# fp32 features and weights on two 64-row strips in six stages of a ten-stage network, three-part bf16 kept in four

## What was changed

In `tok`, `l1`, `ffn1`, `causal`, `ffn2` and `ffn3` the features and the weights stay fp32. VectorE writes the tokens twice side by side (`twice`), 4 fp32 transposes turn them, so that the features lie on partitions 0 to 63 and again on 64 to 127, and half a tile is copied by ScalarE and half by VectorE. A product is one fp32 matmul of 64 contraction rows; where two products follow one another, the second uses the other 64-row strip (`j`). `sparse`, `ffn0`, `l2` and `l3` keep the three bf16 parts. Only their weights (1092 columns) are still split before the first turn; the others are loaded straight into `w_two`. GpSimd writes fp32 tokens for `tok` twice instead of their parts.

```diff
+PART_STAGES = ("sparse", "ffn0", "l2", "l3")
-CHUNK = 1024
+CHUNK = PARTS_N // 2
...
+        def features_by(pe, o, w, xt, j):
+            return pe.matmul(o, w[strip64(j)], xt[strip64(j), :], start=True, stop=True)
+
+        def tokens_by(pe, o, xt, t, w, j=0):
+            r = strip64(j)
+            return pe.matmul(o, xt[r, t * P:(t + 1) * P], w[r], start=True, stop=True)
...
             def turn_features(st, L, src):
-                for s in range(3):
+                if st in PART_STAGES:
...
+                else:
                     for t in range(NT):
-                        two = L.ahead[:, s, src * NT + t, :] if st == "tok" else \
-                            L.parts[:, t, 2 * s:2 * s + 2, :].rearrange("p a d -> p (a d)")
-                        mm = pe.transpose(ps[:, s * 512 + t * P:s * 512 + (t + 1) * P], two, identb[:, :])
+                        twice = L.ahead[:, src * NT + t, :, :] if st == "tok" else L.twice[:, t, :, :]
+                        c = 512 * (t // 2) + P * (t % 2)
+                        mm = pe.transpose(ps[:, c:c + P], twice.rearrange("p a d -> p (a d)"), W("ident"))
...
             def project(st, L, what, src, w, tiles=2):
                 for j in range(tiles):
-                    mm = mm3(pe, ps[:, j * 512:(j + 1) * 512], SW(*w[j]), L.xt[src])
+                    o = ps[:, j * 512:(j + 1) * 512]
+                    if st in PART_STAGES:
+                        mm = mm3(pe, o, SP(*w[j]), L.xt_parts)
+                    else:
+                        mm = features_by(pe, o, SW(*w[j]), L.xt[src], j)
...
                 def first(c):                                   # ffn2
-                    mm3(pe, ps[0:b - a, 0:512], SW("f2_w1", a, b), L.xt[0])
-                    mm3(pe, ps[0:b - a, 512:1024], SW("f2_w3", a, b), L.xt[0]).then_inc(...)
+                    features_by(pe, ps[0:b - a, 0:512], SW("f2_w1", a, b), L.xt[0], 0)
+                    features_by(pe, ps[0:b - a, 512:1024], SW("f2_w3", a, b), L.xt[0], 1).then_inc(...)
...
             def features(st, L, srcs=1):                        # ScalarE
-                if st != "tok":
+                if st in PART_STAGES:
                     act.activation(L.parts[:, :, 1:5:3, :], L.parts[:, :, 0:1, :].broadcast_to([P, NT, 2, 64]), ACT.Copy)
...
+                        copy(L.xt[src][:, 0:256], ps[:, 0:256]).then_inc(*pair.free(st, L.n, "turn", src))
...
-            def split_tokens(st, L):                            # VectorE
+            def tokens_done(st, L):
+                if st in PART_STAGES:
...
+                else:
+                    dve.tensor_copy(L.twice, x32.unsqueeze(2).broadcast_to([P, NT, 2, 64])).then_inc(*tokens_ready.inc(st, L.n))
...
-            for c in range(-(-CHIP_N // CHUNK)):                # VectorE, before the first turn
+            for c in range(2):
                 start(dve.tensor_copy(p1, f))
-                start(dve.tensor_tensor(y, f, p1, ALU.subtract), *(("free", c + 2) if c + 2 < -(-CHIP_N // CHUNK) else ()))
+                start(dve.tensor_tensor(y, f, p1, ALU.subtract))
...
                for other in lanes:                             # VectorE, sparse
-                    dve.wait_ge(*ahead_ready.at(other.n))
```

More of the change, by code:

```diff
@@ L56 @@
     ("c_q", 512), ("c_k", 512), ("c_qs", 512), ("c_ks", 512),
-    ("t_v", 64), ("a_in", 128), ("f0_s1", 64), ("f0_g", 4), ("l1_v", 64), ("f1_g", 8),
-    ("l2_q", 64), ("l2_k", 64), ("l2_v", 64), ("c_v", 32), ("f2_g", 8), ("l3_q", 64), ("l3_k", 64), ("l3_v", 64), ("f3_g", 16),
-    ("f0_e1", 512), ("f1_w1", 1024), ("f2_w1", 16 * ROWS2), ("f2_w3", 16 * ROWS2), ("f3_w1", 2048),
+    ("t_v", 64), ("l1_v", 64), ("f1_g", 8), ("c_v", 32), ("f2_g", 8), ("f3_g", 16),
+    ("f1_w1", 1024), ("f2_w1", 16 * ROWS2), ("f2_w3", 16 * ROWS2), ("f3_w1", 2048),
+    ("a_in", 128), ("f0_s1", 64), ("f0_g", 4), ("f0_e1", 512),
+    ("l2_q", 64), ("l2_k", 64), ("l2_v", 64), ("l3_q", 64), ("l3_k", 64), ("l3_v", 64),
 ]
@@ L94 @@
 WHOLE_AT, WHOLE_N = offsets(WHOLE)
-CHIP_AT, CHIP_N = offsets([(name, PACKED.get(name, n)) for name, n in SPLIT])
+IN_PARTS = [(name, n) for name, n in SPLIT if SPLIT_AT[name][0] >= SPLIT_AT["a_in"][0]]
+CHIP_AT, CHIP_N = offsets([(name, PACKED.get(name, n)) for name, n in SPLIT if (name, n) not in IN_PARTS])
+PARTS_AT, PARTS_N = offsets(IN_PARTS)
 BIAS_AT, BIAS_N = offsets(BIASROW)
@@ L309, in audio_tower @@
         whole = sb("whole", [P, KEPT])
-        w_ab = sb("w_ab", [P, CHIP_N], BF16)
-        w_ca = sb("w_ca", [P, CHIP_N], BF16)
+        w_two = sb("w_two", [P, CHIP_N])
+        w_ab = sb("w_ab", [P, PARTS_N], BF16)
+        w_ca = sb("w_ca", [P, PARTS_N], BF16)
         bias_p = sb("bias_p", [64, 3, 192], BF16)
@@ L347, in SW, with SP @@
             at, n = CHIP_AT[name]
+            return w_two[:, at + a:at + (n if b is None else b)]
+        def SP(name, a=0, b=None):
+            at, n = PARTS_AT[name]
             b = n if b is None else b
@@ L360, in __init__ @@
                 self.stat = sb(f"stat_{n}", [P, 4, 12])
-                self.xt0 = sb(f"xt0_{n}", [P, 3, 512], BF16)
+                xt = sb(f"xt_{n}", [P, 768])
+                self.xt_parts = xt[:, :].bitcast(BF16).rearrange("p (a c) -> p a c", a=3)
                 self.v64 = sb(f"v64_{n}", [P, NT, 65])
@@ L368, in __init__ @@
                 ahead = sb(f"ahead_{n}", [P, 2304])
-                self.ahead = ahead[:, :].bitcast(BF16).rearrange("p (s t c) -> p s t c", s=3, t=12)
                 self.ahead_sq = ahead[:, 0:768].rearrange("p (t d) -> p t d", t=12)
-                self.x = ahead[:, 768:1536].rearrange("p (t d) -> p t d", t=12)
+                self.ahead = ahead[:, 0:1536].rearrange("p (t a d) -> p t a d", t=12, a=2)
+                self.x = ahead[:, 1536:2304].rearrange("p (t d) -> p t d", t=12)
                 self.ahead_stat = sb(f"ahead_stat_{n}", [P, 4, 12])
@@ L384, in __init__ @@
                 self.parts = part(0, 768, BF16).rearrange("p (t a d) -> p t a d", t=NT, a=6)
+                self.twice = part(0, 512).rearrange("p (t a d) -> p t a d", t=NT, a=2)
                 self.sq = part(4864, 256).rearrange("p (t d) -> p t d", t=NT)
@@ L393, in __init__ @@
                 self.xo_part = [part(4736 + 32 * a, 64, BF16) for a in (0, 2)] + [part(5120, 64, BF16)]
-                self.xt = [self.xt0[:, :, :]] + [rows[:, 768 * k:768 * k + 768].bitcast(BF16).rearrange("p (a c) -> p a c", a=3)
-                                                 for k in range(2)]
+                self.xt = [xt[:, 0:512]] + [rows[:, 512 * k:512 * k + 512] for k in range(2)]
         prob_t = sb("prob_t", [P, 4096])
@@ L413, in audio_tower @@
         bias_t = prod[0:64, 0:192]
-        ahead_left = prod[:, 192:960].rearrange("p (t d) -> p t d", t=12)
         def start_signal(name):
@@ L422, in audio_tower @@
         placed = semaphore("placed")
-        packed = [semaphore("packed0"), semaphore("packed1")]
+        weights = semaphore("weights")
         set_v = start_signal("set_v")
@@ L455, in audio_tower @@
         part1_copied = signal("part1_copied")
-        parts_ready = signal("parts_ready")
+        tokens_ready = signal("tokens_ready")
         ahead_ready = signal("ahead_ready")
@@ L488, in mm3t, with strip64 @@
             return pe.matmul(o, xt[:, 2, c], ca, start=False, stop=True)
+        def strip64(j):
+            return slice(64 * j, 64 * j + 64)
+        def features_by(pe, o, w, xt, j):
[3 more added lines that the diff above has]
+            return pe.matmul(o, xt[r, t * P:(t + 1) * P], w[r], start=True, stop=True)
         ATT = {
@@ L557, in _ @@
             pe.wait_ge(scan_loaded, 16)
+            pe.wait_ge(weights, 16 * 21)
             for L in lanes:
@@ L563, in turn_features @@
                 n = L.n
+                if st in PART_STAGES:
+                    pe.wait_ge(*part1_copied.at(st, n))
                 if st != "tok":
-                    pe.wait_ge(*part1_copied.at(st, n))
-                    pe.wait_ge(*parts_ready.at(st, n))
-                ps = pair.take(pe, st, n, "turn", src)[:].bitcast(BF16)
-                for s in range(3):
+                    pe.wait_ge(*tokens_ready.at(st, n))
+                ps = pair.take(pe, st, n, "turn", src)
+                if st in PART_STAGES:
+                    for s in range(3):
+                        for t in range(NT):
+                            two = L.parts[:, t, 2 * s:2 * s + 2, :].rearrange("p a d -> p (a d)")
+                            mm = pe.transpose(ps[:].bitcast(BF16)[:, s * 512 + t * P:s * 512 + (t + 1) * P], two, identb[:, :])
+                else:
                     for t in range(NT):
-                        two = L.ahead[:, s, src * NT + t, :] if st == "tok" else \
-                            L.parts[:, t, 2 * s:2 * s + 2, :].rearrange("p a d -> p (a d)")
-                        mm = pe.transpose(ps[:, s * 512 + t * P:s * 512 + (t + 1) * P], two, identb[:, :])
```

(97 more changed lines are left out.)

## What the kernel has to compute

```python
h = tok(x)                       # cross attention, 8 heads, two sources; q, k, v are 64x64 products
h = h + sparse(layernorm(h))     # 64->128 product, top 30% of tokens, conv and scan
h = h + ffn0(layernorm(h))       # shared MLP and 4 experts, top 2
h = h + l1(layernorm(h))         # attention, 8 heads, the own token masked
h = h + ffn1(layernorm(h))       # 8 experts: gelu(xn @ W1[e]) @ W2[e], top 2
h = h + l2(layernorm(h))         # attention, softmax over the queries
h = h + ffn2(layernorm(h))       # causal attention, then 8 experts: silu(f @ w1) * (f @ w3)
h = h + l3(layernorm(h))         # attention, one head
h = h + ffn3(layernorm(h))       # 16 experts: relu(x @ w1[e] + b1[e]) @ w2[e], top 2
```

## Where the time went without the edit

| | before |
|---|---|
| time, median of 3 runs | 5952.82 us (5952.27 to 5956.86) |
| the profiled execution: own time, span | 5955.21 us, 5953.3 us |
| PE busy | 4468.1 us, 75% |
| PEld (weight loads, overlap PE) | 2040.0 us, 34% |
| DVE busy | 3540.8 us, 59% |
| ACT busy | 2174.3 us, 37% |
| POOL busy | 735.3 us, 12% |
| chain that ended last | PE 65%, DVE 25%, ACT 4%, issue 4% |
| mean granted TensorE clock | 0.824 of full speed |

### Profiler output for the unedited kernel

One profiled execution on the slowest core, in us unless ns is written; L12 is line 12 of the kernel. 1 busy time (PEld: TensorE's weight loads), 2 busy tenths in 40 slices (PEclk: granted clock), 3 DMA queues, 4 the chain that ended last, 5 costly groups with the idle time before them and its releaser, 6 DMA issues.

```text
span 5953.3 us, 71281 instructions
## 1 busy us (share of the span) xinstructions
PE 4468.1 (75%) x26656; PEld 2040.0 (34%) x26656; DVE 3540.8 (59%) x9109; ACT 2174.3 (37%) x3859; POOL 735.3 (12%) x778
## 2 busy tenths in 40 slices
PE   1867788768777688776787777867778677896777
PEld 0333333333333333333333333333333333333343
DVE  5665556655567555665556555666456665575655
ACT  1524235332343334432343423434234342352423
POOL 4210022000210003000030000310003100031000
PEclk9978789778888788886888868888789786897878
DMA  4000000000000000000000000000000000000000
GB/s 87 1 1 1 1 8 1 1 1 1 8 1 1 1 1 8 1 1 1 1 8 1 1 1 1 8 1 1 1 1 8 1 1 1 1 8 1 1 1 2
DMA packets 51310, 25.17 MB, mean 4 GB/s; under 512 B 45451, under 2 KB 49803, under 8 KB 50827
## 3 DMA queue, kind: packets, MB, share of 16 engines
q1 hardware_dynamic: 50955, 20.44, 1.6%
HBM read 16.02 MB, written 4.42 MB: 3 GB/s over the span
## 4 chain that ended last, share of the span: by engine, by line
PE 65%; DVE 25%; ACT 4%; issue 4%; DMA 1%; POOL 0%; SPq 0%; DVEq 0%
PE pair L665 9%; PE heads_bank L688 7%; PE pair L637 7%; PE pair L478 5%; PE pair L479 4%; PE pair L480 4%; PE pair L572 4%; DVE mc_t L1628 4%; PE heads_bank L895 2%; PE pair L933 2%; PE turned_bank L665 2%; PE heads_bank L1015 2%; PE pair L814 2%; DVE arena L1864 2%; PE heads_bank L897 1%
## 5 line engine op out<-in xcount | busy, mean ns | idle before, releaser
L1628 DVE TENSOR_REDUCE mc_t<-pair 128x1 f32<-128x512 f32 (+3 forms) x1504 | 925.6, 657 | 357.5 <-PE pair L637 252.9
L1088 ACT ACTIVATE prob_t<-pair 128x512 f32<-128x512 f32 (+3 forms) x1528 | 800.8, 575 | 739.1 <-PE pair L665 416.1
L637 PE MATMUL pair<-arena 32*128 32x512 f32 (+3 forms) x3008 | 1014.9, 666 | 12.2 <-DVE prod L1986 11.3
L665 PE MATMUL pair<-q_t,arena 32*128 32x512 f32 (+3 forms) x3056 | 949.2, 630 | 0.0
L1309 POOL TENSOR_TENSOR stat<-stat,minus_half 128x4 f32<-128x4 f32 x208 | 224.6, 1082 | 4988.9 <-DVE stat L1573 4887.9
L572 PE MATMUL pair<-identb,arena 128*128 128x128 bf16 x1728 | 207.1, 308 | 668.0 <-ACT arena L1067 647.4
L688 PE MATMUL heads_bank<-prob_t,arena 128*9 128x512 f32 (+4 forms) x3584 | 455.3, 580 | 22.3 <-ACT prob_t L1088 16.8
L1767 DVE TENSOR_TENSOR arena<-arena,pair 128x1024 f32<-128x1024 f32 (+1 forms) x304 | 348.0, 1188 | 196.4 <-PE pair L814 195.1
L478 PE MATMUL pair<-xt,w_ab 128*128 128x512 bf16 (+2 forms) x1040 | 439.0, 422 | 11.0 <-ACT arena L1124 6.2
L479 PE MATMUL pair<-xt,w_ab 128*128 128x512 bf16 (+2 forms) x1040 | 432.5, 416 | 0.0
L480 PE MATMUL pair<-xt,w_ca 128*128 128x512 bf16 (+2 forms) x1040 | 427.9, 411 | 0.0
(11 more groups left out here) (359 smaller groups left out, 7328.0 us busy)
## 6 DMA issues: line engine op xcount, KB each, us to landing
ahead<-in_x SPq DMA_DIRECT2D x18, 384.0 KB, 3.8
prob_t<-in_split SPq DMA_DIRECT2D x6, 512.0 KB, 3.5
skew<-prob_t SPq DMA_DIRECT2D x1, 2264.0 KB, 26.4
whole<-in_whole SPq DMA_DIRECT2D x1, 2099.0 KB, 7.8
out<-rows SPq DMA_DIRECT2D x16, 128.0 KB, 2.0
scan_t<-skew SPq DMA_DIRECT2D x1, 1224.0 KB, 6.6
rope<-in_whole SPq DMA_DIRECT2D x8, 64.0 KB, 2.8
prob_t<-in_split SPq DMA_DIRECT2D x16, 32.0 KB, 2.2
```

The costliest lines, as they stand in the source:

```text
L637: mm = pe.matmul(ps[:, 0:cols], q[strip(h), it * P:(it + 1) * P], k[strip(h), 0:cols], start=True, stop=st != "causal")
L665: mm = pe.matmul(ps[:, c0:512], k[strip(h), jt * P:(jt + 1) * P], q[strip(h), c0:512], start=True, stop=st != "causal")
L1088: act.activation(pb, ps, ACT.Exp, scale=0.25 if st == "causal" else 1.0).then_inc(*pair.free(st, i, "e", jt, h))
L1628: dve.tensor_reduce(neg, ps, AX.X, ALU.max, negate=True).then_inc(*pair.free(st, i, "m", it, h))
```

## On the chip

The edit saved 3.1% of the run time.

| | before | after |
|---|---|---|
| time, median | 5954.84 us (4 runs) | 5773.61 us (4 runs, 5773.37 to 5776.33) |
| ratio, 95% interval | 1 | 0.9692 (0.9675 to 0.9709) |
| the profiled execution's span | 5953.3 us | 5771.9 us |
| first transposes of the first turn start at | 133.0 us | 78.6 us |
| PE busy, instructions | 4468.1 us, x26656 | 4429.2 us, x24088 |

Of the 181.4 us between the spans, 54.4 are gained before the first turn and 127.0 in the eight turns. TensorE lost a tenth of its matmuls and is hardly less busy, and its mean granted clock is lower.

What follows compares the result with a forecast made beforehand. Bounds: VectorE's weight split before the first turn, then the chain through stage heads and TensorE. 5953 - 55 - 8 x 29 = 5666 us; with some taken back for the clock, forecast 5690 us, range 5600 to 5800.

Steps and rivals of the forecast that it cites:

- Setup: Before the first turn: VectorE's weight split needs about 15 to 20 us instead of 74, some 55 us gained once.
- The strips: Large products in the turns: an fp32 pair on two 64-row strips about 0.9 us, 0.4 less; about 15 us a turn.
- The heads: Stage heads: one copy, shorter gap, four transposes, smaller PSUM copies; 2.3 us each for five, 3 for tok, 14 a turn.
- The clock: Whole kernel: clock stays low longer when TensorE has less to do; some gain taken back, 5666 to 5690 us.
- The way to the slower side: Large products: fp32 strips don't overlap, a pair costs 1.72 us, about 5985 us; chance of slower by over 0.2% 0.04.

## Looking back

### Why the prediction was right in direction and range, and 84 us too far

The kernel was forecast at 5690 us, with a range of 5600 to 5800; it took 5773.61 us.

- **The cause of the gain.** The kernels with parts undone form a ladder of spans. From the kernel before (5953.3 us) to the one with the new setup and heads and every product as bf16 (5835.8 us) it is 117.5 us: 54.6 of setup and 62.9 in the turns, from the heads. Large products on two strips on top of it give 147.2 us (5688.6 us), of which at most 29 belong to the slower, strided operands of the kernel compared with, and would count to the heads instead. Making the small products fp32 too costs 83.3 us (5771.9 us). 54.6 + 62.9 + 147.2 - 83.3 = 181.4 us. The largest single source of the gain is the large products on two strips, 118 to 147 us. Each step holds what the clock did in it.
- **Setup: right.** Forecast 55 us, measured 54.4 us: VectorE's work ahead of the skew transfer takes 19.3 us where it took 73.8, and the transfer starts at 45.40 instead of 99.84 us. How much of that reached the end is less exact: with the setup lengthened again by 46.7 us the kernel took only 28 us more, and by the spans the turns gave 16 us back.
- **The strips: right.** Forecast 0.9 us a pair, measured 0.857 us; on one strip a pair takes 1.7 us at 2.4 GHz and 3.4 us at 1.2 GHz, and the whole kernel 6614.5 us. Fifteen us a turn were forecast and 15 to 18 came. The inference from two bf16 matmuls on 64-row strips to fp32 ones held. The Trainium skill ("TensorEngine Tiling (Array Packing)", section When to Use Tiling) gives two-way row tiling for 64 contraction rows; the runs agree.
- **The heads: the pieces right, the sum 2 us a turn too high.** The forecast was 2.3 us for each of five heads and 3 us for tok, 14 us a turn. The spread (0.64 us) and the gap (0.81 us) went, and the transposes fell from 1.45 to 1.12 us. With every product as bf16, from the second lane's last normalisation step to the first large product the five heads took 14.6 us a turn where they had taken 24.5 us, a gain of 9.9 us against the 11.5 us forecast, and tok gained 2.0 us. In the changed kernel, with its fp32 routers, the same five heads took 21.1 us, so only 3.3 us were left.
- **The step that failed: the sum had no term for the small products.** Only pairs of 512-column products were priced. The router, the values and the own-token scores load 128 columns of tokens for 8 to 64 streamed ones, and for these the fp32 form is dearer: a lane's router takes 1.7 us at the lower clock, where the bf16 form took 0.4 us. With only the routers put back in bf16 form the kernel took 5664.06 us, with all small products 5690.45 us. That the latter is the forecast's number is in part luck: the forecast took 17 us too much for the heads and 24 us off for the clock, and these two nearly cancelled.
- **The clock: the right sign, for a reason that the runs don't bear out.** Twenty-four us were taken off for a clock that stays low longer when TensorE has less to do. The mean granted clock did fall, from 0.824 to 0.807. But with less TensorE work (routers in bf16 form) it was 0.823, and with more (ten idle matmuls ahead of five heads) 0.824, and that kernel was 30 us faster. Nor is the clock a term beside the others. It multiplies them: with the routers in bf16 form, l2 went from 41.0 to 38.3 us and causal from 71.4 to 68.9 us, on unchanged instructions, as their granted clock rose from 0.625 to 0.678 and from 0.667 to 0.748. So of the 110 us that the routers cost, 48 are their own, 2.0 us in each of 24 heads, and about 42 are the clock's in those two stages.
- **The way to the slower side** that was named, strips that don't overlap, was priced at 5985 us. With one strip it was 6614.5 us: the forecast took the upper clock level for the longer work, and the mean granted clock was 0.747.

What stays open is which property of the work sets the level: the runs show levels and what they cost, and none separates the causes. What the values and the own scores cost in the whole kernel isn't shown either: with them in bf16 form too, tok and l1 gained 1.2 and 2.1 us a turn, but the kernel came out 26 us slower than with only the routers changed, by clock changes in stages it didn't touch.

### What to carry to other kernels

Price every shape that a change of type touches, the smallest too: a product with the tokens as the loaded operand and few streamed columns is not priced by its columns, and here the fp32 instructions of that shape started 4 to 8 times as far apart as the bf16 ones. Routers in bf16 parts beside fp32 large products would be a way out only if the split of the tokens, which the new heads got rid of, were free; the 5664.06 us were reached without it. A cheaper way, not run, is to put every second router product on the other strip, as all of them use the first one. The own-token scores of l1 do go over to the second strip halfway, and where the two meet (365.39 to 365.78 us of the changed kernel) eight instructions start 0.056 us apart instead of 0.112 us.

Row strips are worth it where the next product of the same kind is at hand: 0.857 us for two against 1.7 us. Where the clock changes between its levels inside each turn, a difference of 0.5% between two versions can be the clock's; the kernel with all small products in bf16 form took 5690.45 us in the median and 5673.89 us in one execution. Compare stage by stage, and look at the stages whose instructions did not change.

### What the runs showed of the hardware that was not expected

- On one 64-row strip TensorE was busy without a pause for 27.5 us and was granted 0.50 of its clock throughout; the same eight pairs on two strips ran at a mean of 0.72 and were done in 10.7 us (2149.74 to 2160.44 us).
- fp32 products with 128 loaded and 8 or 16 streamed columns start 0.213 us an instruction apart at 1.2 GHz, bf16 ones of the same shape 0.027 us. With 32 or 64 streamed columns at 2.4 GHz it is 0.112 us for fp32 on one strip and 0.025 to 0.029 us for bf16.
- The same instructions of l2 took 38.3 or 41.0 us a turn in two kernels that differ only in other stages, and a later start by 46.7 us gave 16 us back over eight turns.
